# Transposes moved from DMA to TensorE and to a second key input, and the products with V turned round, in a fused attention and gated recurrence kernel

**Profile.** The page is one execution under the profiler, slowest core; times in us unless marked ns, Lnnn a source line. Parts: engine busy times, 40 slices in busy tenths (PEclk is TensorE's granted clock), DMA queues, the critical chain, the costliest instruction groups (busy, mean ns, idle before and its releaser), DMA issues.

```text
span 3465.0 us, 82201 instructions; the slowest of 8 cores (3457.2 to 3465.0 us)
## 1 busy us (share of the span) xinstructions
PE 3342.7 (96%) x26788; PEld 2445.0 (71%) x26788; DVE 1950.9 (56%) x5205; ACT 1399.7 (40%) x3350; POOL 424.7 (12%) x382
## 2 busy tenths in 40 slices
PE   2899999999999999999999999999799999999997
PEld 1677777777777777777777777777487878878853
DVE  3555555555555555565565555554455555555458
ACT  0345445445445445444444544544422222222222
POOL 2211111111111111111111111110000000000013
PEclk8999999999999999999999999999899999999999
DMA  8866666666666666666657555551422222222348
GB/s 197 184 155 150 143 142 165 142 142 161 145 143 164 143 141 162 146 141 162 135 128 188 140 126 137 144 134 44 144 81 70 77 80 65 80 71 68 110 155 283
DMA packets 422373, 466.88 MB, mean 135 GB/s; under 512 B 315664, under 2 KB 348432, under 8 KB 411472
## 3 DMA queue, kind: packets, MB, share of 16 engines
q1 hardware_dynamic: 414864, 436.32, 47.8%
q0 software_dynamic: 6976, 25.17, 5.4%
q10 hardware_dynamic: 128, 0.13, 0.0%
HBM read 354.46 MB, written 75.63 MB: 124 GB/s over the span
## 4 chain that ended last, share of the span: by engine, by line
PE 91%; DVE 4%; DMA 2%; issue 2%; ACT 1%; SPq 1%; DVEq 0%; POOL 0%; ACTq 0%; POOLq 0%
PE PB L945 26%; PE PA L922 25%; PE PB L894 7%; PE PA L881 7%; PE PA L1006 6%; PE PA L990 5%; PE PA L934 3%; PE PB L963 3%; PE PB L1006 3%; PE PB L990 2%; PE PA L1055 1%; PE PB L1055 1%; DMA lnf<-lnb 1%; DVE cb L711 1%; SPq L260 0%
## 5 line engine op out<-in xcount | busy, mean ns | idle before, releaser
L818 ACT ACTIVATE ex<-PA 128x512 bf16<-128x512 f32 (+15 forms) x2048 | 799.7, 397 | 1181.5 <-PE PA L881 1176.6
L922 PE MATMUL PA<-lnf,wb 128*128 128x512 bf16 x4096 | 1047.2, 380 | 73.6 <-DMA lnf<-lnb 73.6
L945 PE MATMUL PB<-wb,lnf 128*128 128x256 bf16 x8192 | 1064.4, 273 | 0.2 <-DVE va L646 0.2
L945 PEld LDWEIGHTS PB<-wb,lnf 128*128 128x128 bf16 x8192 | 765.6, 98 | 78.8 <-issue 3.5
L922 PEld LDWEIGHTS PA<-lnf,wb 128*128 128x128 bf16 x4096 | 387.6, 98 | 374.3 <-issue 77.7
L646 DVE CAST va<-PB 128x256 bf16<-128x256 f32 x1024 | 435.1, 425 | 373.5 <-PE PB L945 358.7
L881 PE MATMUL PA<-qb,kf 128*128 128x512 bf16 (+15 forms) x2048 | 561.1, 280 | 3.2 <-ACT ex L818 2.8
L465 POOL TENSOR_SCALAR lnb<-xs,nm,rs 128x1024 bf16<-128x1024 f32 x256 | 306.3, 1197 | 1976.4 <-ACT rs L748 1976.4
L668 DVE TENSOR_TENSOR ex<-ex,mtab 128x64 bf16<-128x64 bf16 x1024 | 213.8, 209 | 485.4 <-ACT ex L818 479.3
L662 DVE CAST kf<-PA 128x512 bf16<-128x512 f32 x512 | 350.2, 684 | 169.1 <-PE PA L922 166.7
L894 PEld LDWEIGHTS PB<-ex,va 128*65 128x65 bf16 x4096 | 333.2, 112 | 146.7 <-issue 5.4
(11 more groups left out here) (131 smaller groups left out, 2997.1 us busy)
## 6 DMA issues: line engine op xcount, KB each, us to landing
xs<-xg SPq DMA_DIRECT2D x256, 512.0 KB, 5.0
wb<-wscr SPq DMA_DIRECT2D x60, 1536.0 KB, 7.9
xs<-xm SPq DMA_DIRECT2D x32, 512.0 KB, 3.9
x1d<-xs SPq DMA_DIRECT2D x32, 512.0 KB, 2.6
x1r<-x1d SPq DMA_DIRECT2D x32, 512.0 KB, 6.8
y<-x1r SPq DMA_DIRECT2D x32, 512.0 KB, 6.7
rbt<-rd SPq DMA_DIRECT2D x64, 128.0 KB, 4.3
ofd<-nrm SPq DMA_DIRECT2D x64, 128.0 KB, 6.5
```

Of the source, the lines that this page charges most:

```text
L818: sc.activation(sub3(ex[A % NEX], 512 * pl + vs, [256, 2], [1, 256 - vs]), sub3(SP2[pl], vs, [256, 2], [1, 256 - vs]), AF.Exp, scale=1.0 / ...
L922: mm = te.matmul(k_bank(u, k), wb[u % 2][:, 256 * dmc + 128 * hl:256 * dmc + 128 * (hl + 1)], lnf[b % 2][:, 2048 * dmc + 512 * g4:2048 * d ...
L945: mm = te.matmul(VP[G % 2], lnf[b % 2][:, 2048 * dmc + 128 * i:2048 * dmc + 128 * (i + 1)], wb[u % 2][:, 2048 + 256 * dmc:2048 + 256 * (dm ...
```

**Timings so far.**

- profiled execution: time / span of slowest core: 3466.57 us / 3465.0 us
- busy: TensorE / VectorE / ScalarE / GpSimd: 3342.7 / 1950.9 / 1399.7 / 424.7 us
- TensorE busy, 0 to 40 / 40 to 80 / 80 to 120 us: 0.00 / 18.15 / 28.21 us
- granted clock in the same: 1.00 / 0.76 / 0.81
- TensorE busy, 1500 to 1540 us (granted clock 1.00): 40.00 us
- TensorE busy, 2800 to 3200 us (granted clock 1.00): 396.06 us
- first and last product with V: 117.1 / 2494.9 us
- DMA packets / MB, under 512 B: 422373 / 466.88 MB, 315664
- share of 16 DMA engines, 1500 to 1540 us: 0.62
- GpSimd normalizing a tile, 128x1024 (L465): 256 times, 1197 ns

**Task.**

```python
# x: (16, 2048, 1024); 16 heads of 64
ln = layernorm(x)
q, k, v = ln @ w_q, ln @ w_k, ln @ w_v           # heads split, q and k scaled by 1/8
att = softmax(where(causal, q @ k.T, -inf))      # per head, 2048 x 2048
x = x + layernorm((att @ v) @ w_u + b_u)
xt = layernorm(x)                                # now a recurrence over the first axis, 16 steps
for t in range(16):
    f, i = sigmoid(xt[t] @ wf.T + c @ uf.T + bf), sigmoid(xt[t] @ wi.T + c @ ui.T + bi)
    c = f * c + i * tanh(xt[t] @ wc.T + c @ uc.T + bc)
y = x + layernorm(tanh(xt @ wo.T + c @ uo.T + bo))
```

**Patch.** The keys come as a second input `xt` with features on partitions. Tiles 0 to 15 (the first sequence) are still normalized by rows, transposed by TensorE through PSUM and evicted by ScalarE. For the later tiles the rows are loaded for the statistics alone; mean and reciprocal deviation go to DRAM and back as a broadcast over partitions, and GpSimd adds and multiplies on the `xt` tile, straight into `lnf`. The products with V take the probabilities (128 keys x 128 queries) as weights and stream V with its column of ones; sums are then beside the rows, and VectorE takes reciprocal and product straight from PSUM, in two blocks of 128 queries. The attention output, and the normalized input of the gates, are transposed on TensorE (16 transposes for each of 32 row tiles) and evicted by ScalarE. The exponential of key tiles 8 to 15 of a quad is one instruction in place of two; the masking instruction is 48 columns wider from tile 3 on.

```diff
@@ TensorE
 def av(A):
     a, i = divmod(A, 16)
     te.wait_ge(s_msk, A + 1)
     te.wait_ge(s_vev, A + 1)
-    if i == 0 and a > 0:
-        te.wait_ge(s_ave, a)
-    for hq in range(4):
-        mm = te.matmul(PB[0:65, 256 * hq + vs:256 * (hq + 1)],
-                       va[a % 2][:, 260 * i + 65 * hq:260 * i + 65 * (hq + 1)],
-                       ex[A % NEX][:, 256 * hq + vs:256 * (hq + 1)],
-                       start=(i == 0 and hq % 2 == 0), stop=(i == 15), ...)
+    for blk in range(i // 8, 2):
+        if i == 0 and a > 0:
+            te.wait_ge(s_nrm, 2 * a - 1 + blk)
+        for hq in range(4):
+            q0 = 256 * hq + 128 * blk
+            mm = te.matmul(PB[:, 512 * blk + 65 * hq:512 * blk + 65 * (hq + 1)],
+                           ex[A % NEX][:, q0:q0 + 128],
+                           va[a % 2][:, 260 * i + 65 * hq:260 * i + 65 * (hq + 1)],
+                           start=(i == 0 and hq == 0), stop=(i == 7 + 8 * blk), ...)
     mm.then_inc(s_av, 1)
+def transpose_x(z):                      # 16 tiles, at the start
+    te.wait_ge(s_ap, z + 1)
...
+    for c in range(8):
+        mm = te.transpose(T0[z % 2][:, 128 * c:128 * (c + 1)],
+                          lnb[z % 4][:, 128 * c:128 * (c + 1)], identb)
+    mm.then_inc(s_t0, 1)
...
+for z in range(4):
+    transpose_x(z)
 for G in range(END + 16):
...
+    if G < 12:
+        transpose_x(4 + G)
...
 for n in range(NF):                      # the gates
...
+    if m == 0 and t > 0 and w - 1 < NU:
+        transpose_l2(w - 1)
+    if m == 4 and w < NU:
+        transpose_l2(w)
+    if m == 0 and w < NU:
+        transpose_of(w)
+    if m == 4 and w + 1 < NU:
+        transpose_of(w + 1)
@@ GpSimd
-def apply_ln(z):
-    gp.wait_ge(s_rs, z + 1)
-    if z >= 4:
-        gp.wait_ge(s_tr[z % 4], 16 * (z // 4))
-    gp.tensor_scalar(lnb[z % 4], xs[z % 4], nm[z % 4], rs[z % 4],
-                     ALU.add, ALU.mult).then_inc(s_ap, 1)
+def apply_ln(z):                         # z >= 16; apply_rows(z) is the old form, for z < 16
...
+    x3 = sub3(xt[k], 0, [128, 8], [1, 128])
+    gp.tensor_tensor(x3, x3, sub3(bc[z % 4], 0, [0, 8], [2, 128]), ALU.add
+                     ).then_inc(s_sh, 1)
+    gp.wait_ge(s_sh, z - 15)
+    gp.tensor_tensor(sub3(lnf[b % 2], 128 * j, [2048, 8], [1, 128]), x3,
+                     sub3(bc[z % 4], 1, [0, 8], [2, 128]), ALU.mult).then_inc(s_ap, 1)
@@ SyncE
-def transpose_ln(z): ...
-    sp.dma_start_transpose(out=sub3(lnf[b % 2], 128 * j, [2048, 8], [1, 128]),
-                           in_=lnb[z % 4]).then_inc(s_tr[z % 4], 16)
+def load_xt(z): ...
+    sp.dma_start(out=xt[(z - 16) % 3], in_=xt_d[b, j]).then_inc(s_xt[(z - 16) % 3], 16)
+def store_stats(z): ...
+    sp.dma_start(out=bass.AP(mrd.tensor, mrd.offset + 256 * z, [[2, 128], [1, 2]]),
+                 in_=mr[z % 4]).then_inc(s_ms[z % 4], 16)
+def load_stats(z): ...
+    sp.dma_start(out=bc[z % 4], in_=bass.AP(mrd.tensor, mrd.offset + 256 * z, [[0, 128], [1, 256]])
+                 ).then_inc(s_bc[z % 4], 16)
@@ VectorE
-def normalize(a): ...
-    ve.tensor_mul(nrm[0:64, :], avs[0:64, :], rbt[0:64, :]).then_inc(s_nrm, 1)
+def normalize(a, blk):                   # blk 0 at step 10 of the quad, blk 1 at step 2 of the next
+    ve.wait_ge(s_av, 16 * a + (8 if blk == 0 else 16))
...
+    chain(ve.reciprocal(sub3(r, 0, [1, 4], [1, 1]), sub3(PB, 512 * blk + 64, [65, 4], [1, 1])))
+    chained()
+    ve.tensor_tensor(sub3(nrm[a % 2][blk], 0, [64, 4], [1, 64]),
+                     sub3(PB, 512 * blk, [65, 4], [1, 64]),
+                     sub3(r, 0, [1, 4], [0, 64]), ALU.mult).then_inc(s_nrm, 1)
@@ ScalarE
-def evac_av(a): ...  def row_ln(a): ...  def row_exp(a): ...
+def evac_t0(z): ...  def evac_of(w): ...  def evac_l2(w): ...   # sc.copy of a transposed 128x1024
```

More of the change, by code:

```diff
@@ L102, in build_program @@
     qb = [at(f"qb{i}", 1024, BF16) for i in range(2)]
[L103 to L106, removed]
+    o_nrm = here()
+    nrm = [[at(f"nrm{p}_{k}", 256, BF16) for k in range(2)] for p in range(2)]
+    rec = [[at(f"rec{p}_{k}", 4, F32) for k in range(2)] for p in range(2)]
+    o_cuo = here()
+    top[0] += 4096
     o_xs = here()
@@ L112, in build_program @@
     ones1 = at("ones1", 128, BF16)
-    mtab = at("mtab", 64, BF16)
+    mtab = at("mtab", 256, BF16)
     bnb = [at(f"bnb{i}", 12, F32) for i in range(4)]
     mv = [at(f"mv{i}", 2, F32) for i in range(4)]
-    nm = [at(f"nm{i}", 1, F32) for i in range(4)]
-    rs = [at(f"rs{i}", 1, F32) for i in range(4)]
+    mr = [at(f"mr{i}", 2, F32) for i in range(4)]
+    bc = [at(f"bc{i}", 256, F32) for i in range(4)]
     eps = at("eps", 1, F32)
@@ L150, in build_program @@
     tt = [at(f"tt{i}", 256, F32, o_qb + 1024 * i) for i in range(4)]
+    xt = [xs[3]] + [at(f"xt{i}", 1024, F32, o_lnb + 4096 * (i - 1)) for i in (1, 2)]
+    ofr = [at(f"ofr{i}", 1024, BF16, o_cuo + 2048 * i) for i in range(2)]
     xmt = xs[0:2]
@@ L155, in build_program @@
     bo_row = at("bo_row", 1024, BF16, o_lnb + 6144)
-    cuo = [at(f"cuo{i}", 1024, BF16, o_avs + 2048 * i) for i in range(2)]
+    cuo = [at(f"cuo{i}", 1024, BF16, o_cuo + 2048 * i) for i in range(2)]
     hs = [at(f"hs{i}", 1024, F32, o_lnf1 + 4096 * i) for i in range(8)]
@@ L170, in build_program, with n_scores @@
         SP2 = [PA[:, 0:512], PA[:, 512:1024]]
+        T0 = [PB[:, 512 * i:512 * (i + 1)].bitcast(BF16) for i in range(2)]
+        TO = PB[:, 1536:2048].bitcast(BF16)
+        TL = [PA[:, 1024:1536].bitcast(BF16), PB[:, 1024:1536].bitcast(BF16)]
         KP = [PA[:, 1024:1536], PA[:, 1536:2048]]
         VP = [PB[:, 1024:1280], PB[:, 1536:1792]]
+        def n_scores(A, pl):
+            a, i = divmod(A, 16)
+            return 24 * a + (2 * i + pl + 1 if i < 8 else 9 + i)
         def k_bank(u, k):
@@ L185, in build_program @@
         s_cf = {n: sem("s_cf_" + n) for n in FFN}
-        s_x = [sem(f"s_ldx{i}") for i in range(4)]
-        s_tr = [sem(f"s_tr{i}") for i in range(4)]
+        s_x = [sem(f"s_ldx{i}") for i in range(3)]
+        s_xt = [sem(f"s_ldxt{i}") for i in range(3)]
+        s_ms = [sem(f"s_ms{i}") for i in range(4)]
+        s_bc = [sem(f"s_bc{i}") for i in range(4)]
+        s_t0 = sem("s_t0")
+        s_e0 = sem("s_e0")
         s_dve = sem("s_dve")
@@ L203, in build_program @@
         s_av = sem("s_av")
[L204 to L207, removed]
         s_nrm = sem("s_nrm")
-        s_nst = sem("s_nst")
+        s_nst = [sem(f"s_nst{i}") for i in range(2)]
         s_wl = {n: sem("s_wl_" + n) for n in FFN}
-        s_of = [sem(f"s_of{i}") for i in range(2)]
+        s_ofr = [sem(f"s_ofr{i}") for i in range(2)]
+        s_tof = sem("s_tof")
+        s_oe = sem("s_oe")
         s_xm = [sem(f"s_xm{i}") for i in range(2)]
@@ L221, in build_program @@
         s_x1st = [sem(f"s_x1st{i}") for i in range(2)]
-        s_tr2 = [sem(f"s_tr2_{i}") for i in range(2)]
+        s_t2 = sem("s_t2")
+        s_l2e = sem("s_l2e")
         s_l2st = [sem(f"s_l2st{i}") for i in range(2)]
@@ L266, in load_w @@
                 sp.dma_start(out=wb[u % 2], in_=wscr[u % 4]).then_inc(s_w[u % 2], 16)
[L268 to L274, removed]
             def store_nrm(a):
-                sp.wait_ge(s_nrm, a + 1)
                 b, n = divmod(a, 4)
[L279 to L282, removed]
+                for blk in range(2):
+                    sp.wait_ge(s_nrm, 2 * a + blk + 1)
+                    sp.dma_start(out=ofd[b, 128 * blk:128 * (blk + 1), 256 * n:256 * (n + 1)],
+                                 in_=nrm[a % 2][blk]).then_inc(s_nst[a % 2], 16)
             def load_ffn(name):
@@ L289, in load_ffn, with load_ofr @@
                                  ).then_inc(s_wl[name], 16)
[L291 to L298, removed]
+            def load_ofr(w):
+                t, st = divmod(w, 2)
+                for i in range(2):
+                    sp.wait_ge(s_nst[i], 64 * (t + 1))
+                if w >= 2:
+                    sp.wait_ge(s_tof, w - 1)
+                sp.dma_start(out=ofr[w % 2], in_=ofd[t, 128 * st:128 * (st + 1), :]
+                             ).then_inc(s_ofr[w % 2], 16)
             def load_xm(w):
@@ L342, in load_x1 @@
                              ).then_inc(s_x1r[f % 8], 16)
-            for z in range(4):
+            for z in range(3):
                 load_x(z)
@@ L349, in _ @@
             sp.dma_start(out=incc, in_=inc_d).then_inc(s_small, 16)
-            for z in range(4):
-                transpose_ln(z)
-                load_x(z + 4)
+            for z in range(3, 6):
+                load_x(z)
             for G in range(END + 16):
@@ L364, in _ @@
                                  ).then_inc(s_wst[(u - 1) % 2], 16)
-                if G < 16:
-                    transpose_ln(4 + G)
-                    load_x(8 + G)
-                z = 15 + G // 4
[L369 to L376, removed]
+                if G < 17:
+                    load_x(6 + G)
+                if G == 10:
+                    load_xt(16)
```

(139 more changed lines are left out.)

203 lines of the change are left out of this document (105 added, 98 removed).

**Predicted.** TensorE was taken to bound the kernel nearly everywhere. From 3469.7 us, 59 less for products with V, 40 less at the start and 28 more for added transposes gave 3399 us, range 3355 to 3455 us.

**Outcome.** The edit cost 34.6% of the run time.

| | before | changed |
|---|---|---|
| time, median | 3470.56 us (4 runs) | 4676.36 us (4 runs, lowest 4662.41) |
| ratio | 1 | 1.346, 95% interval 1.342 to 1.350 |
| profiled execution: time / span | 3466.57 / 3465.0 us | 4677.6 / 4675.8 us |
| first and last product with V | 117.1 / 2494.9 us | 111.9 / 3667.0 us |
| from there to the end | 970 us | 1009 us |

A forecast was written before the change was run, and what follows sets the result against it.

The forecast's parts named there:

- ScalarE, VectorE and DMA have room: Other engines beside TensorE: claimed to have slack, so they got no term, though GpSimd's two passes may crowd VectorE.
- Products with V: Attention stage on TensorE: 6144 products of 65 streamed columns at 30 ns, 184 us in all, 59 us less.
- strongest way to slower: Products with V: 128-column weight loads no longer hidden, at 98 ns; products 602 us, kernel 3757 us; slower by over 2%: 0.12.
- Start: First 117 us: TensorE waits 73.6 us for transposed tiles, of which 40 us were to be taken back, new transposes included.
- Added transposes: Stage that TensorE fills: 512 added transposes of 128 columns, at half of 109 ns, 28 us more.
- GpSimd's passes: Key tiles: two GpSimd passes over each may crowd VectorE; no term given.

**Why the prediction was wrong.**

The main cause of the measured outcome: the change sends the statistics of every key tile through DRAM in a store of 128 pieces of 8 bytes, and SyncE waits for this store to land before it issues the broadcast and anything for the next tile. The store took 10.2 us to land; SyncE stood at it for 2475 us, and every load of keys and weights stood behind. With the store in one piece of 1 KB, read from one partition, and every wait left in place, the kernel took 3507.6 us in place of 4676.4 us.

The 1206 us between 3470.6 and 4676.4 us come apart like this: +1169 us for the pieces (4676.4 against 3507.6 us), +47 us for the rest of the round trip (3507.6 against 3460.9 us with no statistics through DRAM from tile 20 on), +40 us for the second load of the keys and GpSimd's two passes in place of the DMA transpose (3460.9 against 3420.5 us with the old key path), and -51 us for all else in the change (3420.5 us against 3471.1 us before beside it, ratio 0.9845, interval 0.9825 to 0.9865). The terms with 3507.6 and 3460.9 us rest on one run each, and the kernel before moved by up to 9 us between the sets of runs. Pieces and wait are not two terms that add up: with the pieces left and the wait moved, about 960 us of the same loss went.

Point by point:

- "ScalarE, VectorE and DMA have room": this is the step that failed. The prediction gave the DMA side no number (before the change the DMA engines were 0.62 busy) and the statistics' round trip no term at all. What counted for this trip was not its bytes but the order in the queue: store, the tile's two loads, wait for the landing, broadcast, and only then the next store and loads. A tile had 9.3 us before the change; the store alone took 10.2 us to land, a round 13.9 us. With the broadcast waiting for a store two tiles older, the kernel took 3690 and 3730 us: about 960 us of the loss were this wait.
- The share itself was no constant. The 8-byte pieces alone, with nobody waiting for them, raised the DMA share from 0.56 to 0.91 and the kernel from 3461 to 3647 us; the 4 KB packets of other transfers went from 183 to 308 ns. That fits with the kernel staying at 3.7 ms when only the wait was moved: its DMA engines were 0.91 to 0.97 busy. What in the memory or the engines does this, no run here shows, nor whether it is the size of the pieces, their number or the 128 partitions that they come from. The Trainium skill, "DMA: Bandwidth & Descriptors", section Specifications, has transfers below 512 B done as read-modify-write; the direction agrees (8-byte pieces 4676 us, one piece of 1 KB 3508 us), and no run tried 512 B itself. Its section "Queues, rings and completion order" says that a semaphore increment lands only after every earlier write from that DMA engine; the trace agrees in so far as the 8-byte packets of a store were recorded at 1486.9 to 1487.8 us and its landing was seen at 1492.6 us.
- Products with V, forecast at 30 ns each and 59 us less: right in kind. They took 32.5 ns each (eight in 0.26 us), so 200 us in place of 243 us. With the old key path put back, the whole stage became 66 us shorter (2312 against 2378 us); the run does not part what is left beside the 43 us into its causes. The feared cost of loading 128x128 weights for 65 columns did not come: this was the prediction's strongest way to slower, and it was the wrong one. Its 3757 us also has a slip, as it takes off the 59 us twice: with 602 in place of 184 us for the products the sum gives 3399 - 184 + 602 = 3817 us.
- Start, forecast at 40 us less: with the old key path the first product with V came at 98.7 in place of 117.1 us, 18 us earlier; in the full change only 5 us. The wait for DMA transposes was replaced by others: with the old key path TensorE waited 31.8 us for ScalarE's eviction and 11.1 us for GpSimd. Taking back most of a wait because its cause is removed was too much.
- Added transposes, forecast at 28 us: 56 ns each, 29 us for 512. The part behind the last product with V grew by 37 us with the old key path (39 us in the full change); the other 8 us are not traced to a cause.
- GpSimd's passes, left without a term: two of 2.39 us in place of one of 1.20 us. They do crowd VectorE: its mask took 271 ns with the old path and 733 ns with the two passes. The Trainium skill, "SBUF — State Buffer", section "SBUF: two separate sides", says that VectorE and GpSimd share a pair of ports that one of them locks for a whole instruction; the trace agrees, with a mask of up to 2.7 us beside passes of 2.4 us. But with no statistics through DRAM this cost TensorE nearly nothing (199.67 us busy of 200), as VectorE had the slack.
- The granted clock fell from 1.00 to 0.85 in the attention stage. It is an effect: where TensorE was fed again (no statistics through DRAM, both costs of GpSimd left in) it was 1.00.

For the old key path with all else changed, 3415 us was worked out after the result, with the measured 32.5 ns for a product, and 3420.5 us measured. That it came so near is in part luck: the start gave 22 us less than its term and the end cost 9 us more, but the attention stage gave 23 us more than the products explain.

**What to carry to other kernels.**

In this kernel the price of a new transfer lay in three things and not in its size: in what pieces it wrote, whether the queue that issued it waited for its landing, and what else stood behind it in that queue. Before a layout change is credited with what it removes, draw the loop it closes (here statistics, store, landing, broadcast, pass, next load) and compare its length with the time of one round. If per-partition scalars must be turned to lie along the free axis, look first for a way that doesn't write them to DRAM in 8-byte pieces.

**What the runs showed of the hardware.**

- A store of 1 KB as 128 pieces of 8 bytes, once per 9 to 14 us on each of 8 cores, landed in 10.2 us (median, changed kernel) and slowed the other DMA traffic of the core: 4 KB packets 183 to 308 ns with the stores alone, DMA share 0.56 to 0.91 at fewer GB/s (182 to 168).
- A broadcast of 1 KB of DRAM to 128 partitions did little of the kind where its row had been stored long before: share 0.64, 4 KB packets 199 ns, its own 1 KB packets 85 ns. Right behind a store of its row in 8-byte pieces its own packets took 309 ns.
- Products with 128x128 weights and 65 streamed columns run at 32.5 ns each, eight in a row, as do products of 16 columns with 65-column weights (33 ns).
- GpSimd adds or multiplies two float32 operands of 128x1024 in 2385 ns, against 1197 ns for one operand with two per-partition scalars; a masking instruction of VectorE beside it takes 733 ns on average in place of 271 ns.
